# An attention and mixture-of-experts block: one output projection is issued two units later, its addition moves behind the rope, and GpSimd's full-unit additions are issued in halves by head

## What was changed

The projection of the second chunk of the head pair before (`project_out(m - 1, 1 - p, 1)`) is issued at unit 6 instead of unit 4 where p is 0 and a next n follows. Its addition into `yacc` on VectorE moves, for the same pair, from ahead of the first diagonal addition to behind `rope_parts(i + 1, 1)`. GpSimd adds each of the units 3 to 6 into `sumf` as two instructions of 512 elements a partition, one for each head, instead of one of 1024; each half waits for the same half of the unit before. The counts of additions follow.

```diff
-POOL_SUMS, DVE_SUMS = 7, 4
-SUMMED = {0: 2, 1: 3, 2: 4, 3: 5, 4: 5, 5: 6, 6: 7, 7: 1, 8: 3, 9: 4}
+POOL_SUMS, DVE_SUMS = 10, 4
+SUMMED = {0: 2, 1: 3, 2: 4, 3: 6, 4: 6, 5: 8, 6: 10, 7: 1, 8: 3, 9: 4}
...
-                if v == (3 if hoisted else 4) and before:
+                if v == (3 if hoisted else 6 if more and p == 0 else 4) and before:
                     project_out(m - 1, 1 - p, 1, projections)
...
-                    summed_add(None, done, sumf[:], by_head(u - 1), by_head(u))
+                    for h in range(2):
+                        summed_add(None, done, sumf[:, h, :], by_head(u - 1)[:, h, :], by_head(u)[:, h, :])
                 else:
-                    summed_add(v, done, sumf[:], sumf[:], by_head(u))
+                    for h in range(2):
+                        summed_add(SUMMED[v - 1] - 1 + h, done, sumf[:, h, :], sumf[:, h, :], by_head(u)[:, h, :])
...
                             normalise(m, 0)
                             split_context(m, 0)
-                            if before:
-                                add_out(m - 1, b if p == 1 else 1 - b, 1)
+                            if p == 1:
+                                add_out(m - 1, b, 1)
...
                         diagonal_sums(n, p, 0)
                         if more and p == 0:
                             rope_parts(i + 1, 1)
+                            if before:
+                                add_out(m - 1, 1 - b, 1)
                         diagonal_sums(n, p, 1)
                         diagonal_sums(n, p, 2)
```

## The computation

```python
q = (hidden_states @ Wq).reshape(N, S, N_HEADS, D_HEAD).transpose(0, 2, 1, 3)
...
q = _rope(q)
k = _rope(k)
...
scores = (scores + alibi[None]) / math.sqrt(D_HEAD)
scores = 30.0 * jnp.tanh(scores / 30.0)
scores = jnp.where(causal[None, None], scores, -jnp.inf)
probs = jax.nn.softmax(scores, axis=-1)
ctx = jnp.einsum('bhst,bhtd->bhsd', probs, v)
ctx = ctx.transpose(0, 2, 1, 3).reshape(N, S, N_HEADS * D_HEAD)
return ctx @ Wo + bo
...
x = x + _layernorm(_L0_attn_ref(_layernorm(x, axis=-1), ...), axis=-1)
x = x + _layernorm(_L0_ffn_ref(_layernorm(x, axis=-1), ...), axis=-1)
```

## The kernel as it stood

| | |
|---|---|
| time, median of 3 runs | 1296.32 us (1294.64 to 1298.33) |
| the profiled execution | 1295.17 us, span 1293.5 us |
| TensorE, VectorE, ScalarE, GpSimd busy, share of the span | 93%, 75%, 59%, 48% |
| chain that ended last, by engine | PE 60%, DVE 20%, issue 8%, POOL 5% |
| `L1045` GpSimd addition of a full unit, in place, 64 times | 2512 ns each |
| `L1281` addition of a projected chunk, 60 times | 1216 ns each |

### Its profile

The page is one execution under the profiler, slowest core; times in us unless marked ns, Lnnn a source line. Parts: engine busy times, 40 slices in busy tenths (PEclk is TensorE's granted clock), DMA queues, the critical chain, the costliest instruction groups (busy, mean ns, idle before and its releaser), DMA issues.

```text
span 1293.5 us, 20701 instructions
## 1 busy us (share of the span) xinstructions
PE 1201.5 (93%) x6448; PEld 836.4 (65%) x6448; DVE 973.6 (75%) x1378; ACT 762.7 (59%) x976; POOL 619.1 (48%) x550
## 2 busy tenths in 40 slices
PE   5979999999999999999999999999678899999997
PEld 4756666656566566565656656656446778888886
DVE  7648879788797887978879788797778655454554
ACT  4557675675767757667676766767634534242333
POOL 2457566765756756676575675667323310000000
PEclk9999999999999999999999999999788999999998
DMA  5693352423523235232362332524011200000000
GB/s 158 230 297 93 89 130 50 100 60 80 131 51 95 61 78 133 50 94 65 74 138 49 90 67 72 131 46 119 1 58 61 86 13 17 1 11 6 0 16 16
DMA packets 56518, 100.68 MB, mean 78 GB/s; under 512 B 25449, under 2 KB 31977, under 8 KB 56073
## 3 DMA queue, kind: packets, MB, share of 16 engines
q1 hardware_dynamic: 56475, 100.14, 30.5%
HBM read 34.89 MB, written 14.81 MB: 38 GB/s over the span
## 4 chain that ended last, share of the span: by engine, by line
PE 60%; DVE 20%; issue 8%; POOL 5%; ACT 3%; SPq 2%; DMA 1%; POOLq 0%; DVEq 0%; ACTq 0%
PE PS L457 23%; PE PS L588 12%; PE PS L569 7%; PE PS L721 7%; PE PS L570 6%; DVE ST L1196 3%; PE PS L604 3%; DVE ST L1194 3%; DVE ts L1179 3%; POOL sumf L1045 2%; DVE EO L1178 2%; DVE stats L1132 1%; ACT PR L896 1%; DVE EO L1186 1%; SPq L366 1%
## 5 line engine op out<-in xcount | busy, mean ns | idle before, releaser
L876 ACT ACTIVATE PR<-PS 128x1024 f32<-128x1024 f32 (+1 forms) x320 | 300.0, 937 | 275.5 <-PE PS L570 260.6
L896 ACT ACTIVATE PR<-PR 128x1024 f32<-128x1024 f32 (+1 forms) x320 | 312.1, 975 | 0.0
L588 PE MATMUL PS<-PR,VS 128*64 128x512 f32 (+3 forms) x1536 | 283.8, 496 | 3.4 <-POOL PR L1036 2.1
L569 PE MATMUL PS<-QSa,KKa 128*128 128x512 f32 (+3 forms) x768 | 264.5, 356 | 4.3 <-ACT PR L876 3.4
L570 PE MATMUL PS<-QSb,KKb 68*128 68x512 f32 (+3 forms) x768 | 255.2, 349 | 0.0
L1036 POOL TENSOR_SCALAR_AFFINE_SELECT PR<-PR 128x256 f32<-128x256 f32 x256 | 138.7, 554 | 190.2 <-ACT PR L896 189.3
L588 PEld LDWEIGHTS PS<-PR,VS 128*64 128x64 f32 x1536 | 99.6, 137 | 153.0 <-issue 126.3
L569 PEld LDWEIGHTS PS<-QSa,KKa 128*128 128x128 f32 x768 | 146.9, 191 | 61.5 <-ACT PR L876 28.8
L457 PE MATMUL PS<-XTh,WF 128*128 (+1 forms) x528 | 179.2, 400 | 3.6 <-DVE yacc L1452 1.8
L1045 POOL TENSOR_TENSOR sumf<-sumf,PR 128x1024 f32<-128x1024 f32 x64 | 160.7, 2512 | 22.2 <-ACT PR L896 14.2
L570 PEld LDWEIGHTS PS<-QSb,KKb 68*128 68x128 f32 x768 | 146.6, 191 | 14.5
(11 more groups left out here) (138 smaller groups left out, 2175.1 us busy)
## 6 DMA issues: line engine op xcount, KB each, us to landing
QSa<-ST SPq DMA_DIRECT2D x256, 128.0 KB, 2.4
QSb<-ST SPq DMA_DIRECT2D x128, 128.0 KB, 2.4
KKa<-ks_scratch SPq DMA_DIRECT2D x64, 128.0 KB
WFr<-in_wf SPq DMA_DIRECT2D x17, 384.0 KB, 3.0
ks_scratch<-ST SPq DMA_DIRECT2D x6, 1024.0 KB, 4.3
v_scratch<-V SPq DMA_DIRECT2D x2, 2048.0 KB, 7.7
KKb<-ks_scratch SPq DMA_DIRECT2D x32, 128.0 KB
VS<-v_scratch SPq DMA_DIRECT2D x16, 256.0 KB, 3.3
```

What stands on the lines that cost most here:

```text
L569: pe.matmul(dst, KKa[b][:, keys], QSa[:, 2 * p + hh, q], start=True, stop=False)
L588: mm = pe.matmul(CTX[s0 // CH][DH * hh:DH * (hh + 1), s0 % CH:s0 % CH + w], VS[b][:, t, :], PR[:, u % NP, col:col + w], start=v in CHUNK_S ...
L876: act.activation(PR[:, u % NP, 0:w], SC[:, u % 2, 0:w], ACT.Tanh, scale=1.0 / (CAP * DH ** 0.5)).then_inc(tanh_done, 1)
L896: act.activation(PR[:, u % NP, 0:w], PR[:, u % NP, 0:w], ACT.Exp, scale=CAP).then_inc(exp_done, 1)
```

## On the chip

Change in run time: +1.1%.

The changed kernel takes 1310.36 us (median, 1308.71 to 1310.96) against 1295.71 us for the kernel before in the same comparison: 1.0106 times as long, 95% interval 1.009 to 1.0122. The change makes the kernel 14.65 us slower.

What follows compares the result with a forecast made beforehand. TensorE was taken to set the attention's pace, with two first-pair gaps behind VectorE. Gains of 7 x 1.1 plus 8 x 0.5, about 12 us, gave 1284 us, between 1269 and 1306 us.

Steps and rivals of the forecast that it cites:

- both of its gaps: First pair, TensorE behind VectorE: 1.5 us at unit 4, about 0.7 us at row sums; about 33 us over 15 n.
- What the halves give: VectorE's rope cast and subtraction beside GpSimd's additions: pieces half as long give back about 2.4 us in each n.
- The step that failed: Where b is 0, output-weight split after the later projection: masks of units 8 and 9 about 1.7 us later; 0.5 us expected.
- The wait for the addition: Projection at unit 9 needs the addition, now after about 3.4 us of rope: a new wait of about 1.2 us.
- The gain left over: Each n: 2.3 us less the new 1.2 us wait at unit 9 leaves 1.1 us.
- the 2.3 us of old waits: TensorE's waits at unit 4 and the first pair's end, counted as 2.3 us an n before the new wait.
- The other side that was named: VectorE still waits out both halves; unit 9 waits about 3.5 us, 1.3 us an n lost, about 1315 us; slower 0.24.

## Afterwards

### Why the prediction was wrong

**Main cause of the outcome.** The change joins a gain and a larger loss. Adding the units in halves alone makes the kernel 1.85% faster (1272.77 us against 1297.48 us in that comparison). The move takes more than that back, in two parts of like size. With the halves and the addition behind the rope, the projection still at unit 4, the kernel took 1291.26 us; the projection at unit 6 on top of it makes 1310.36 us. The last step makes it slower than before: where b is 0, GpSimd may split the new output weights only after that projection, its masks of units 8 and 9 stand behind the split, and TensorE waits 2.74 us for them in each such first pair and then works about 2.5 us longer at half its clock. That pair grew from 30.96 to 33.87 us (32.8 to 34.0 us over the seven groups).

**What bounds the kernel: right, but the gaps were counted too high.** TensorE sets the pace. The prediction gave both of its gaps, 1.5 us at unit 4 and 0.7 us at the pair's end, to each of 15 n and named their 33 us as the most to be won. The trace of before lists the first gap twelve times and the second seven times between 200 and 900 us, because the second comes only where b is 0. In the whole loop 14 gaps of about 1.5 us and eight of at most 0.7 us hold about 27 us. The halves alone closed nearly all of them: the first pairs fell from 30.96 and 30.12 us to 28.90 and 28.51 us, 24.7 us in the whole kernel.

**What the halves give: right, also in size.** 2.4 us on VectorE were forecast for the rope's cast and subtraction; they fell from 5.92 to 3.71 us, 2.2 us. The Trainium skill, page "SBUF — State Buffer", section "SBUF: two separate sides", says that GpSimd shares a pair of ports with those VectorE instructions that run in a two-port mode or read two inputs from SBUF, and that whichever starts first holds it for its whole instruction while the other stands still. The trace agrees: before, the cast began at 630.29 beside a GpSimd addition that lasted from 629.41 to 632.35, and ended 0.56 us after it, where it takes 0.69 us without such a neighbour.

**The step that failed: the split behind the later projection.** The prediction saw the chain from the projection over the split to the masks, but set the delay at 1.7 us and still booked a gain of 0.5 us for each n with b = 0. Measured were a 2.74 us wait and a loss of 2.91 us in that pair. The wait was set 1.0 us too short, and 0.8 us of that shows in the chain itself: beside VectorE's rope subtraction (651.21 to 653.39) the split's subtraction took 1.59 us instead of the 1.33 us of before, and the first mask behind it 1.39 us instead of 0.86 us, so that the contexts of unit 8 started 4.5 us after the projection's end. The larger miss is that a wait was priced as idle time alone. After it the granted clock stood at 0.50 for some 5.5 us; contexts and projection took 5.55 us instead of 3.06. The old gaps of 2.3 us won, less 2.74 us of waiting and 2.5 us of slow work, make the loss of 2.9 us.

**The wait for the addition: seen, and right in size where b is 1.** 1.2 us were forecast at unit 9, and 1.0 us came (29.57 us for the pair against 28.51 us with the halves alone). The gain left over was set at 1.1 us an n and came out at 0.55 us (30.12 to 29.57 us), since only the 1.5 us gap was there to win. Where b is 0 the same wait is 2.3 to 2.4 us, as GpSimd's weight split then runs beside VectorE's work: with the projection at unit 4 two VectorE instructions beside it took 1.4 us longer than with b = 1. The prediction left that out. In the changed kernel this wait hides behind the masks, and moving the split behind the masks brought it out, at 1294.96 us.

**What the prediction credited to the move.** It set the 2.3 us of old waits down as won by move and halves together. The halves alone win them: with them the wait at unit 4 does not appear, so the later projection could only lose. The other side that was named, VectorE waiting out both halves, did not happen; that its 1315 us lies near the measured 1310.36 us is coincidence, for the time came out slow by another way.

### What to carry to other kernels

When an instruction that other engines wait for is issued later, follow each of its semaphores to what stands behind the waiter in that engine's program order: here a small weight split held up the masks behind it. When one part of a change shortens the wait that the other part is meant to dodge, time the first part alone, for the dodge may have nothing left to win. A wait of TensorE is priced with the clock that follows it, not by its idle time alone.

### What the runs showed of the hardware

TensorE's granted clock fell to half (1.2 GHz) after idle stretches of 2.3 to 2.7 us inside a loop that is otherwise almost without gaps. In the stretch shown, after 2.74 us, it stood at 0.50 for about 5.5 us and cost 2.5 us; in one of the seven groups it fell only behind the contexts, and that pair took 32.8 us. After six waits of 2.37 to 2.39 us, in one execution, it fell three times and three times not; a pair took 32.47 us with the fall and 30.93 us without. After a 1.58 us wait in the kernel before and a 1.02 us wait in the kernel after it stayed at full. Whether this uncertain fall is also why the changed kernel with the weight split behind the masks spreads from 1290.13 to 1298.59 us was not tested; the kernel before spreads almost as far (1293.54 to 1299.20 us), and its profiled execution kept the full clock from 200 to 900 us.

Halving GpSimd's additions is not free for GpSimd: two halves took 2.5 us beside a quiet VectorE and 3.5 us beside the rope's cast, against 2.4 and 2.9 us for the whole addition. VectorE's gain outweighs it here: GpSimd stands idle for 4.0 us ahead of these additions, while VectorE works through the first pair almost without a pause.

The two engines slow each other both ways. In the kernel after, a mask that takes 0.40 us alone took 1.39 us beside VectorE's rope subtraction, and that subtraction took 2.18 us beside the weight split, against 1.23 us in the n with b = 1.
